# Graph attention and convolution on one core: load order of block 0's adjacency, order of the support halves, and a halved transpose at the start of layer 2

**Profiler page.** How to read it: one execution, slowest core, us unless ns; L and a number is a source line. 1 busy time by engine, 2 the same in 40 slices (tenths; PEclk the granted TensorE clock), 3 DMA queues, 4 the chain that set the end, 5 groups by cost and what they waited for, 6 DMA issues and landing times.

```text
span 989.1 us, 17033 instructions
## 1 busy us (share of the span) xinstructions
PE 957.7 (97%) x5248; PEld 511.4 (52%) x5248; DVE 744.4 (75%) x1878; ACT 612.1 (62%) x762; POOL 184.1 (19%) x495
## 2 busy tenths in 40 slices
PE   5899999999999999999999999999989999999996
PEld 3454555555555555555555555555544444444574
DVE  4579898898988989888898888988892444454476
ACT  4477788888888888878788787887861000000010
POOL 1002132331313313143131431313220000000000
PEclk9899999999999999999999999999999999999998
DMA  9939999899989889898898988989892344324401
GB/s 234 237 96 232 201 243 230 241 232 204 243 217 250 224 203 244 218 255 218 204 243 211 256 227 200 243 201 262 187 189 42 89 101 102 78 58 93 101 23 35
DMA packets 372035, 182.13 MB, mean 184 GB/s; under 512 B 352544, under 2 KB 361760, under 8 KB 361760
## 3 DMA queue, kind: packets, MB, share of 16 engines
q1 hardware_dynamic: 372000, 181.70, 76.0%
HBM read 72.35 MB, written 20.97 MB: 94 GB/s over the span
## 4 chain that ended last, share of the span: by engine, by line
PE 84%; DVE 4%; DMA 1%; issue 1%; ACT 0%; SPq 0%; DVEq 0%
PE s_E L441 31%; PE s_O L454 20%; PE s_E L499 19%; PE s_O L456 10%; PE s_E L491 2%; PE s_E L540 2%; DMA s_M<-adj 1%; DVE s_M L955 1%; DVE s_junk L886 1%; DVE s_negs L973 0%; DVE s_nt L1015 0%; SPq L318 0%; DVE s_X L955 0%; DVE s_colsum L968 0%; DVE s_ny L1018 0%
## 5 line engine op out<-in xcount | busy, mean ns | idle before, releaser
L441 PE MATMUL s_E<-s_hT,s_hI 128*128 128x512 f16 x1536 | 339.0, 381 | 3.1 <-DVE s_logits L911 2.6
L454 PE MATMUL s_O<-s_sup,s_PT 128*128 128x512 f16 x1024 | 334.6, 379 | 0.6 <-DMA s_PT<-s_X 0.6
L456 PE MATMUL s_O<-s_sup,s_PT 128*128 128x256 f16 x1024 | 279.1, 273 | 0.0
L441 PEld LDWEIGHTS s_E<-s_hT,s_hI 128*128 128x128 f16 x1536 | 150.7, 98 | 183.2 <-issue 6.1
L499 PE MATMUL s_E<-s_M,s_hT 128*128 128x512 fp8e4 x896 | 197.5, 379 | 2.6 <-DMA s_M<-adj 2.6
L694 ACT ACTIVATE s_M<-s_M,s_negmax 128x1024 f32<-128x1024 f32 x128 | 145.5, 1137 | 53.9 <-DVE s_negmax L950 53.9
L454 PEld LDWEIGHTS s_O<-s_sup,s_PT 128*128 128x128 f16 x1024 | 100.2, 98 | 121.5 <-issue 0.9
L886 DVE SCALAR_TENSOR_TENSOR s_junk<-s_A 128x1024 f16<-128x1024 f32 x128 | 156.8, 1225 | 0.0
L943 DVE CUSTOM_DVE_ANT_0 s_M<-s_E,s_negs 128x1024 f32<-128x1024 f32 x128 | 156.3, 1222 | 0.3 <-issue 0.3
L704 ACT ACTIVATE s_M<-s_M 128x1024 f16<-128x1024 f32 x96 | 101.5, 1057 | 67.4 <-DVE s_M L955 60.0
L499 PEld LDWEIGHTS s_E<-s_M,s_hT 128*128 128x128 f16 x896 | 87.6, 98 | 103.4 <-issue 3.0
(11 more groups left out here) (129 smaller groups left out, 710.1 us busy)
## 6 DMA issues: line engine op xcount, KB each, us to landing
s_A<-in_adj_dram SPq DMA_DIRECT2D x64, 1024.0 KB, 5.1
adj<-s_U SPq DMA_DIRECT2D x16, 1024.0 KB, 5.0
s_x<-in_x_dram SPq DMA_DIRECT2D x8, 512.0 KB, 4.8
out_dram<-s_A SPq DMA_DIRECT2D x32, 128.0 KB, 1.7
s_PT<-s_M SPq DMA_TRANSPOSE x96, 4.5
s_PT<-s_X SPq DMA_TRANSPOSE x32, 4.4
s_PT<-in_L_gnn_edge_w_dram SPq DMA_DIRECT2D x1, 256.0 KB, 3.8
s_PT<-in_L_gnn_weight_dram SPq DMA_DIRECT2D x1, 256.0 KB, 4.1
```

What stands on the lines that cost most here:

```text
L441: last = nc.tensor.matmul(E[w % NE][:, half * CH:(half + 1) * CH], hI[:, b, s, k, :], hT[:, m, k, col:col + CH], start=(n == 0), stop=(n = ...
L454: nc.tensor.matmul(O[b][:, :], PT[:, w, t * P:(t + 1) * P], sup[:, j, :], start=(j == 0), stop=False)
L456: last = nc.tensor.matmul(O[b][:, 0:D], PT[:, w, PC + t * P:PC + (t + 1) * P], sup[:, j, 0:D], start=False, stop=(j == NB - 1))
```

**Timings so far.**

| | before |
|---|---|
| median of 3 runs | 991.57 us (991.03 to 994.86) |
| the profiled execution | 990.88 us, span 989.1 us |
| TensorE busy | 957.7 us (97%) |
| VectorE busy | 744.4 us (75%) |
| ScalarE busy | 612.1 us (62%) |
| DMA, share of 16 engines | 76.0% on the main queue |
| mean granted TensorE clock | 0.992 of full speed |

**Computes.**

```python
def layer0(x, adj, weight, bias, node_w, edge_w):
    node_att = softmax(x @ node_w, axis=0)
    h = x @ edge_w
    e = where(adj > 0, h @ h.T, -9e15)
    edge_att = softmax(e, axis=1)
    return adj * (node_att * edge_att) @ (x @ weight) + bias

def layer1(H, adj, W, b):
    A = adj + eye(n)
    d = sum(A, axis=0) ** -0.5
    A = d[:, None] * A * d[None, :]
    return tanh((A @ H) @ W.T + b)

x = layernorm(x + layer0(x, adj, ...))
x = layernorm(x + layer1(x, adj, ...))
```

**Modification.** Three places. In the preamble the two loads of block 0's adjacency are issued after the transposes of the last group of x, instead of one ahead of them and one behind; the loads of the two biases go behind the transposes of the second layer's weight; and ScalarE converts the last group of h ahead of the first negation of the adjacency. In block 0, ScalarE's halves of supports 6 and 7 each go one exponential earlier, and VectorE does its part of support 7 ahead of the first check of block 1's adjacency; both checks stand later. At the start of layer 2 the second tile is transposed as two halves with a semaphore for the first: the first half is issued ahead of the weight transposes of the last block, and TensorE waits for the second half only at its 17th of 32 row tiles.

```diff
--- before.py
+++ after.py
@@ -169,6 +169,7 @@
         xt_loaded = [sem(f"xt_loaded{g}") for g in range(NG)]
         wt_loaded = sem("wt_loaded")
         a_loaded = [sem(f"a_loaded{i}") for i in range(2)]
+        at_half = sem("at_half")
         u_stored = sem("u_stored")
         at_loaded = [sem(f"at_loaded{i}") for i in range(AB)]
         ident_zero = sem("ident_zero")
@@ -296,16 +297,16 @@
             load_group(7)
             transpose_group(5)
             transpose_group(6)
-            sp.dma_start(A[:, 0, :], adj_halves[0, 0]).then_inc(a_loaded[0], 16)
             transpose_group(7)
-            sp.dma_start(A[:, 1, :], adj_halves[0, 1]).then_inc(a_loaded[1], 16)
-            for b, (dest, source) in enumerate(((b0_sb, b0), (b1_sb, b1))):
-                sp.dma_start(dest[:, :], bass.AP(source.tensor, source.offset, [[0, P], [1, D]])
-                             ).then_inc(b_loaded[b], 16)
+            for h in range(2):
+                sp.dma_start(A[:, h, :], adj_halves[0, h]).then_inc(a_loaded[h], 16)
             for s in range(2):
                 sp.wait_ge(w1_split, s + 1)
                 sp.dma_start_transpose(w16[:, s, :, :, :].rearrange("p o k n -> p (o k) n"), w1_halves[s]
                                        ).then_inc(wt_loaded, 16)
+            for b, (dest, source) in enumerate(((b0_sb, b0), (b1_sb, b1))):
+                sp.dma_start(dest[:, :], bass.AP(source.tensor, source.offset, [[0, P], [1, D]])
+                             ).then_inc(b_loaded[b], 16)
             for h in range(2):
                 refill_adj(0, h, adj_halves[1, h])
 
@@ -343,14 +344,19 @@
                 sp.dma_start_transpose(AT[:, k, :].rearrange("p (t r) -> p t r", r=P), source
                                        ).then_inc(at_loaded[k], 16)
 
+            def load_transposed_half(k, h, signal):
+                sp.dma_start_transpose(AT[:, k, h * HALF:(h + 1) * HALF].rearrange("p (t r) -> p t r", r=P),
+                                       adj8[k * P:(k + 1) * P, h * HALF:(h + 1) * HALF]).then_inc(signal, 16)
+
             for w in range(W):
                 sp.wait_ge(pt_loaded[w], 16 * (NB - 1))
             sp.wait_ge(u_stored, 16 * (NB // 2 - 1))
             load_transposed(0, pair_rows(0))
             store_pair(NB - 1, pair_rows(NB // 2 - 1))
+            load_transposed_half(1, 0, at_half)
             for w in range(W):
                 transpose_piece(NB - 1, 1, w)
-            load_transposed(1, pair_rows(1))
+            load_transposed_half(1, 1, at_loaded[1])
             sp.wait_ge(u_stored, 16 * (NB // 2))
             for w in range(W):
                 sp.wait_ge(pt_loaded[w], 16 * NB)
@@ -520,8 +526,10 @@
 
             pe.wait_ge(w1_scaled, 1)
             pe.wait_ge(at_loaded[0], 16)
-            pe.wait_ge(at_loaded[1], 16)
+            pe.wait_ge(at_half, 16)
             for jj in range(NB):
+                if jj == NB // 2:
+                    pe.wait_ge(at_loaded[1], 16)
                 pe.wait_ge(g_split, jj + 1)
                 last = aggregate_tile(0, jj)
             last.then_inc(ag_done, 1)
@@ -746,11 +754,11 @@
             high_h(4)
             high_h(5)
             high_h(6)
+            high_h(7)
             for g in range(2, 6):
                 act.wait_ge(xt_loaded[g], 32)
             act.wait_ge(a_loaded[0], 16)
             negate(0, 0, first=True)
-            high_h(7)
             negate(0, 1, first=True)
             act.wait_ge(a_loaded[1], 16)
             negate(0, 2, first=True)
@@ -769,11 +777,11 @@
             act.wait_ge(w1_split, 2)
             high_part(0, 0, 0, first=True)
             high_support(5)
+            high_support(6)
             exps(0, 0, 2)
-            high_support(6)
+            high_support(7)
             high_part(0, 0, 1)
             exps(0, 0, 3)
-            high_support(7)
             high_part(0, 0, 2)
             high_part(0, 0, 3)
             convert_half(1, 1, 0)
@@ -1069,11 +1077,11 @@
             low_support(5)
             low_part(0, 0, 0)
             low_support(6)
-            check(1, 0)
             low_support(7)
             low_part(0, 0, 1)
+            check(1, 0)
+            low_part(0, 0, 2)
             check(1, 1)
-            low_part(0, 0, 2)
             low_part(0, 0, 3)
             dve.wait_ge(sup_split, 2 * NG)
             nc.vector.tensor_reduce(small[:, 0:1], logits[:, :], AX.X, ALU.max).then_inc(node_dve, 1)
```

**Estimate beforehand.** The prediction took TensorE, busy for 97% of the span, to bound the kernel. Its terms, 5.0 + 1.0 + 1.3 = 7.3 us off 991.6 us, gave 984.3 us, range 980.0 to 989.5 us.

**After the run.** Change in run time: -0.72%.

| | before | changed |
|---|---|---|
| median | 991.3 us (4 runs, 990.84 to 994.86) | 985.01 us (4 runs, 984.9 to 985.8) |
| the profiled execution | 990.88 us, span 989.1 us | 984.99 us, span 983.2 us |
| ratio to before | | 0.9928, 95% interval 0.9909 to 0.9948 |
| mean granted TensorE clock | 0.992 | 0.995 |

The kernel became faster by 6.3 us by the medians, 5.9 us by the two spans, and 7.1 us by the ratio. On a second chip, with 5 runs of the changed kernel, the ratio was 0.9925 (0.9912 to 0.9938), or 7.4 us.

What follows compares the result with a forecast made beforehand.

Steps and rivals of the forecast that it cites:

- TensorE's idle time was on the path: Whole kernel: TensorE is busy for 97% of the span, so removing its idle stretch shortens the whole, if the masks keep up.
- The wait for the last group: Last group of x: with the adjacency behind all transposes, most of TensorE's 3.27 us wait goes, 3 us gained.
- The clock in the last group: Last group of x: twelve matmuls took 5.30 us at clock 0.50, against 2.76 us before; keeping the clock gains 2.5 us.
- The late adjacency: Block 0: adjacency halves land later, but the late group already held back their first use; 0.5 us taken off.
- The support halves in a row: Before block 1's scores: the 2.57 us wait shrinks about 1.3 us, part lost to block 1's mask; net 1 us.
- The early half of the second tile: Start of layer 2: the 2.65 us wait goes, about 1.3 us returns before the last product; net gain 1.3 us.

**Why the prediction was right in its size, and where a step of it was wrong.**

The main cause of the measured gain is the load order at the end of x. With the two adjacency loads of block 0 put behind all transposes of x, the bias loads behind those of the weight and the last conversion of h ahead of the first negation, and nothing else changed, the kernel took 986.83 us against 992.82 us for the kernel before on the same chip (ratio 0.9941, 0.9926 to 0.9955): 5.9 us. The whole change gave 6.3 us by the medians and 7.1 us by the ratio on one chip, and 7.4 us by its ratio of 0.9925 on another.

Point by point:

- **TensorE's idle time was on the path.** The prediction took a wait of TensorE ahead of the first block as time of the whole. That held: TensorE is busy for 99.9% or more of the stretch between 100 and 700 us in both kernels, so nothing between absorbed the lead. With the load order alone, the scores of block 1 started 35.73 - 29.45 = 6.3 us earlier and the last product 682.41 - 676.07 = 6.3 us earlier (each counted from the start of the second last group of x, in one execution of each kernel).
- **The wait for the last group: 3 us forecast, 3.3 us measured.** Its 3.27 us went to nothing: 24 matmuls ran in 5.35 us without a break. The adjacency half ahead of the transposes had held them: with this 1 MB no longer ahead, the last transpose's issue took 1.33 us instead of 3.88 us. The Trainium skill says, in "DMA: Bandwidth & Descriptors", section "Queues, rings and completion order", that each DMA engine consumes its descriptors in the order of the ring. The trace agrees as far as it goes: the transposes came sooner once the load stood behind them.
- **The clock in the last group: 2.5 us forecast, 2.7 us measured.** The granted clock was 0.50 (1.2 GHz) from 45 to 51 us, after the idle stretch of 3.27 us, and 1.00 (2.4 GHz) there in the changed kernel. That the idle stretch brought the clock down was only argued by the prediction; filling it with 12 matmuls whose result nobody reads showed it. The group landed as late as before, the clock stayed at 1.00, its matmuls took 2.76 us instead of 5.30 us, and the last product started 2.7 us earlier. The Trainium skill gives, in "TensorE: Matmul & The Clock Gate", section "Back-to-back issue gap", N / 1.2 ns from one isolated matmul of N columns to the next at the low clock and N / 2.4 + 2.5 ns at the full one. From this an estimate for twelve of 512 columns is 5.1 and 2.6 us; the trace, with 5.30 and 2.76 us, is near both.
- **The late adjacency: 0.5 us taken off, which was too much.** ScalarE waited 0.76 us for the second half, but the masks of block 0 did not wait for that: the maximum of block 0 came at 57.73 us instead of 63.88 us, 6.15 us earlier, where the prediction's terms give 5.0 us. This small excess made good what the early half, below, did not bring.
- **The support halves in a row: 1 us net forecast, 1.4 us measured** (the last product starts at 674.64 us with this part and at 676.07 us without it, the second tile transposed whole in both; their times, 986.07 and 986.83 us, are too close to tell apart). The wait ahead of the scores of block 1 fell from 2.57 to 1.10 us. What the forecast had left out is that this wait, too, had lowered the clock: behind 2.57 us of waiting the 48 matmuls took 12.16 us, where 10.52 us is usual. And as it had said, the masks of the next two blocks took much back: TensorE now waits 2.1 us for them, where it waited 0.5 us.
- **The early half of the second tile: 1.3 us net forecast, and this step failed.** The forecast kept the right exchange, a wait at the start of layer 2 (2.65 us, gone) for one ahead of the last product, but sized the latter at 1.3 us and put nothing for the clock on either side. That wait grew from 0.58 to 3.12 us, by 2.5 us. Behind it the clock was 0.50, and the last product took 729.65 - 716.78 = 12.9 us instead of 11.35 us, 1.5 us more. By these terms layer 2 starts 2.5 + 1.5 - 2.65 = 1.4 us later, and so it does beside the kernel with the tile whole (690.10 against 688.66 us). But that kernel pays at the start of layer 2: behind its wait of 2.65 us the clock fell to 0.61 and 0.53, and it took 255.2 us from there to the end, the changed one 253.6 us. At the end of the span the two are 0.2 us apart. The times say the same: with the tile whole again the kernel kept its ratio (0.9929 against 0.9925), and the early half put alone into the kernel before gave 0.9992 (0.9981 to 1.0002), 0.8 us of gain with an interval from 1.9 us of gain to 0.2 us of loss. So it gained little, if anything; the forecast 1.3 us is inside that interval, but the way to it was wrong.
- **The place was the fault, and this is shown.** With the half issued behind the last block's weight transposes instead of ahead of them the kernel took 981.91 us (ratio 0.9895 against 0.9925), the last product waited 0.54 us and layer 2 only 0.65 us, and the clock stayed at 1.00 through both.

The sum, 7.3 us forecast and 6.3 to 7.4 us measured, was near in part by luck: one term was too small (6.15 us instead of 5.0 us at block 0's maximum), another brought less than its 1.3 us, and the clock behind three other waits stood in no term. Open is how often the clock falls ahead of the last product and ahead of layer 2. Both traces of the changed kernel show the first; the wait of 2.65 us ahead of layer 2 kept the clock in one trace and lost it in another.

**What to carry to other kernels.**

A wait of the bounding engine costs its own length, and where the granted clock is 0.50 behind it, the slow matmuls after it too: here 3.27 us of waiting cost about 6 us. Before you move a transfer ahead to end a wait, look at what stands behind it in the same queue and how late that is already: 4.85 us of issue in front of a transpose that was 0.58 us late took back the gain of 2.65 us. The half placed behind the weight transposes gave 4.2 us against the whole tile at the same place (981.91 against 986.07 us). And when the times contradict a sum of waits, look at the granted clock behind every wait that is left: the kernel with the tile whole reached layer 2 1.4 us ahead of the changed one and lost 1.7 us there at the low clock.

**What the runs showed of the hardware.**

- A fill of otherwise useless matmuls kept the granted clock at 1.00 where a wait of 3.3 us had lowered it to 0.50, and made the kernel 3.6 us faster (988.92 us against 992.82 us) although TensorE did more work.
- Waits of nearly the same length did not cost the same: behind a wait of 3.12 us the clock was 0.50 in the window from 717 to 719 us and 0.66 in the next, behind one of 3.52 us it was 0.50 in three windows of 2 us. With the early half alone, twelve executions took from 989.68 to 994.06 us, the longer ones at the lower mean granted clock (0.988 against 0.995).
- Shorter idle stretches had both outcomes. With 2.57 us ahead of the scores of block 1 the clock fell to 0.50. With 2.65 us ahead of layer 2 it stayed at 1.00 in the kernel before, and fell to 0.61 and 0.53 in the next two windows in the changed kernel with its tile whole; with 3.01 us there (load order alone) it fell to 0.58 and 0.57. Each fall there went with 1.5 us or more from the start of layer 2 to the end (255.1 and 255.2 us, against 253.2 to 253.6 us). What made the difference is not shown.
